# GpSimd normalises from mean and power; Gram of tile 5 and pair 0's mixes moved forward

## The edit

GpSimd's normalising of the odd tiles and of tile 6 computes (x - mean) * power in place of x * power + offset, and waits for its own power instead of VectorE's offset. VectorE no longer makes the offset of pair 3, which nothing reads any more; those of pairs 0 to 2 stay for ScalarE. VectorE finishes both feature halves of pair 0's mix before it begins pair 1's. TensorE takes the Gram of tile 5 between the transposes of pairs 1 and 2.

```diff
             def normalise_odd(p):
 
-                pool.wait_ge(x_shift_ready, p + 1)
+                pool.wait_ge(rstd_ready, p + 1)
                 pool.nop(nofuse=True)
                 t = 2 * p + 1
-                nc.gpsimd.tensor_scalar(xn[:, t, 0:D], x_sb[:, t, :], x_rstd[:, t:t + 1], x_shift[:, t:t + 1],
-                                        ALU.mult, ALU.add).then_inc(xn_odd_ready, 1)
+                nc.gpsimd.tensor_scalar(xn[:, t, 0:D], x_sb[:, t, :], x_mv[:, t, 0:1], x_rstd[:, t:t + 1],
+                                        ALU.subtract, ALU.mult).then_inc(xn_odd_ready, 1)
 
             def normalise_last():
 
                 t = TILES - 2
-                nc.gpsimd.tensor_scalar(xn[:, t, 0:D], x_sb[:, t, :], x_rstd[:, t:t + 1], x_shift[:, t:t + 1],
-                                        ALU.mult, ALU.add).then_inc(xn_odd_ready, 1)
+                nc.gpsimd.tensor_scalar(xn[:, t, 0:D], x_sb[:, t, :], x_mv[:, t, 0:1], x_rstd[:, t:t + 1],
+                                        ALU.subtract, ALU.mult).then_inc(xn_odd_ready, 1)
@@ VectorE's order
             mix_left(0, 0, 1)
             mix_left(0, 1, 1)
-            x_offset(3)
             mix_right(0, 0, 1)
+            mix_right(0, 1, 1)
             mix_left(1, 0, 1)
-            mix_right(0, 1, 1)
             mix_right(1, 0, 1)
@@ TensorE's order
             gram_tile(3)
             gram_tile(2)
             transposes(1)
+            gram_tile(5)
             transposes(2)
             gram_tile(4)
-            gram_tile(5)
             hidden(0, 0, 1)
             transposes(3)
```

## The program it belongs to

```python
def _layernorm(x, axis=-1, eps=1e-05):
    m = jnp.mean(x, axis=axis, keepdims=True)
    v = jnp.var(x, axis=axis, keepdims=True)
    return (x - m) / jnp.sqrt(v + eps)

def attn(x, ...):                      # x (8, 1024, 256), 32 heads of 8
    q, k, v = split(x @ Wqkv_w.T + Wqkv_b)
    a = einsum('bthd,bshd->bhts', q, k)          # no softmax
    ctx = einsum('bhts,bshd->bthd', a, v)
    # normalised for each head over tokens and its 8 features, gn_w, gn_b
    return ctx @ out_w.T + out_b

def ffn(x, ...):
    xp = pad(x)                                   # over tokens
    x_mixed = k[0] * xp[:, :-2] + k[1] * xp[:, 1:-1] + k[2] * xp[:, 2:]
    h = einsum('bsd,pdm->bspm', x_mixed, W1) + b1           # 9 paths of 64
    stacked = einsum('bspm,pmd->bspd', h, W2) + b2
    idx = argmax(tanh(x_mixed @ Wo1 + bo1) @ Wo2 + bo2)     # one path for each token
    return layernorm(x + stacked[idx], gamma, beta)

xn = _layernorm(x)
out = x + attn(xn, ...) + ffn(xn, ...)
```

## The kernel as it stood

| | before |
|---|---|
| measured time | 69.78 us, median of 2 runs (69.57 to 69.99) |
| the profiled execution: its time; span of its slowest core | 69.72 us; 67.9 us |
| TensorE busy in the span (core 1) | 62.0 us, 91% |
| VectorE, ScalarE, GpSimd busy | 52.2, 37.7, 27.0 us |
| TensorE busy in 14.5 to 21 and 21 to 55 us, all cores | 6.50 of 6.50 and 34.00 of 34.00 us |
| granted TensorE clock up to 55 us, all cores | 1.00 |

### One profiled run, no edit

The page is one execution under the profiler, slowest core; times in us unless marked ns, Lnnn a source line. Parts: engine busy times, 40 slices in busy tenths (PEclk is TensorE's granted clock), DMA queues, the critical chain, the costliest instruction groups (busy, mean ns, idle before and its releaser), DMA issues.

```text
span 67.9 us, 1150 instructions; the slowest of 8 cores (66.7 to 67.9 us)
## 1 busy us (share of the span) xinstructions
PE 62.0 (91%) x377; PEld 51.6 (76%) x377; DVE 52.2 (77%) x153; ACT 37.7 (55%) x67; POOL 27.0 (40%) x33
## 2 busy tenths in 40 slices
PE   3999597999999999999999999999999999999900
PEld 1333595978989874599889787999999999899800
DVE  4447398899999947984586999598989998735940
ACT  0440369998858499696993296999165005220000
POOL 3104757730000009607193059379499440030400
PEclk9999999999999999999999999999999999999996
DMA  0696307999899300000000000000000000900044
GB/s 0 195 192 164 111 9 232 281 194 277 289 291 381 145 0 10 0 0 0 0 5 0 0 0 0 10 0 0 0 0 0 0 0 3 315 0 0 5 146 163
DMA packets 3014, 5.80 MB, mean 85 GB/s; under 512 B 432, under 2 KB 2480, under 8 KB 2880
## 3 DMA queue, kind: packets, MB, share of 16 engines
q1 hardware_dynamic: 2400, 5.13, 25.1%
q10 hardware_dynamic: 576, 0.52, 3.0%
q0 software_dynamic: 32, 0.07, 1.3%
HBM read 4.68 MB, written 1.05 MB: 84 GB/s over the span
## 4 chain that ended last, share of the span: by engine, by line
PE 70%; DMA 18%; DVE 4%; ACTq 1%; issue 1%; DVEq 1%
PE ps_bank L946 24%; PE ps_bank L1029 13%; DMA x_sb<-x 10%; DMA w_sb<-w 8%; PE ps_bank L1118 5%; PE ps_bank L1010 4%; PE ps_bank L1013 3%; PE ps_bank L1016 3%; PE ps_bank L960 3%; PE ps_bank L1043 2%; PE ps_bank L990 2%; DVE x_sb L826 1%; PE ps_bank L1134 1%; PE ps_bank L1129 1%; DVE u L815 1%; PE ps_bank L1102 1%
## 5 line engine op out<-in xcount | busy, mean ns | idle before, releaser
L307 POOL TENSOR_TENSOR hm_lo<-hm,hm_hi 128x512 fp32r<-128x512 f32 (+1 forms) x10 | 13.7, 1383 | 9.1 <-ACT hm_hi L420 9.0
L946 PE MATMUL ps_bank<-w_hi,hm_hi 128*128 128x256 f32 x40 | 11.6, 294 | 0.1
L1029 PE MATMUL ps_bank<-xm,w_sb 128*128 128x256 f32 x40 | 9.8, 384 | 0.1
L946 PE MATMUL ps_bank<-w_lo,hm_hi 128*128 128x256 f32 x32 | 9.0, 281 | 0.0
L946 PE MATMUL ps_bank<-w_hi,hm_lo 128*128 128x256 f32 x32 | 9.0, 281 | 0.0
L665 DVE SCALAR_TENSOR_TENSOR hm<-chosen,late_sb,ps_bank 128x512 f32<-128x512 bf16 (+1 forms) x10 | 7.0, 741 | 1.4 <-ACT chosen L388 1.3
L946 PEld LDWEIGHTS ps_bank<-w_hi,hm_hi 128*128 128x128 f32 x40 | 7.6, 189 | 0.7 <-POOL hm_lo L307 0.3
L1029 PEld LDWEIGHTS ps_bank<-xm,w_sb 128*128 128x128 f32 x40 | 7.2, 190 | 1.1 <-DMA w_sb<-w 0.3
L312 POOL TENSOR_TENSOR w_lo<-w_sb,w_hi 128x256 fp32r<-128x256 f32 x4 | 2.8, 724 | 11.3 <-ACT w_last L408 11.3
L990 PE MATMUL ps_bank<-xn 128*128 128x257 f32 (+1 forms) x32 | 6.2, 331 | 0.7 <-POOL xn L293 0.7
L1187 PE MATMUL ps_bank<-warm 128*128 128x512 bf16 x16 | 5.7, 533 | 1.2 <-DVE warm L833 1.2
(11 more groups left out here) (134 smaller groups left out, 145.9 us busy)
## 6 DMA issues: line engine op xcount, KB each, us to landing
w_sb<-w SPq DMA_DIRECT2D x2, 640.0 KB, 9.5
attn_w_sb<-attn_w SPq DMA_DIRECT2D x1, 1280.0 KB, 10.3
late_sb<-late SPq DMA_DIRECT2D x1, 896.0 KB, 12.5
out<-x_sb SPq DMA_DIRECT2D x3, 256.0 KB, 2.2
x_sb<-x ACTq DMA_DIRECT2D x4, 128.0 KB, 5.7
x_sb<-x SPq DMA_DIRECT2D x4, 128.0 KB, 5.4
out<-x_sb SPq DMA_DIRECT2D x2, 128.0 KB, 2.1
early_sb<-early POOLq DMA_DIRECT2D x1, 73.0 KB, 6.3
```

The source lines that it names most:

```text
L307: nc.gpsimd.tensor_tensor(hm_lo[g][0:r, j, :], hm[0:r, j, :], hm_hi[g][0:r, j, :].bitcast(F32), ALU.subtract).then_inc(hm_lo_ready, 1)
L946: return mm(ps, lhs, rhs, start=False, stop=False, skip_group_check=True)
L1029: last = mm(ps_h[n][:, toks], w1_sb[:, c, chunk(j)], xm[:, c, GT * g + PT * first:GT * g + PT * (first + pairs)], start=(c == 0), stop=(c ...
```

## Expected

TensorE was taken to set the time from 13.8 us on; of some 0.6 us by which the first FFN product could start earlier, 0.2 to 0.3 would show: 69.78 less 0.25, about 69.5 us (68.9 to 70.0 in 8 of 10).

## Timing with the edit

Slower: a run takes 11.3% more time than it did.

| | before | changed | ratio, 95% interval |
|---|---|---|---|
| first measurement | 69.97 us (69.57 to 70.38) | 77.77 us (77.26 to 78.25) | 1.113, 1.107 to 1.119 |
| second, all cores of the changed kernel at full clock | 69.72 us (69.49 to 70.19, and one of 76.40) | 71.75 us (71.47 to 71.93) | 1.028, 1.024 to 1.032 |

The change makes the kernel slower.

What follows compares the result with a forecast made beforehand.

Steps and rivals of the forecast that it cites:

- TensorE sets the time from its first FFN product on: TensorE, from 13.8 us on: sets the time, as the table shows it busy for all of 14.5 to 55 us.
- nothing but the start of this product can shift the end: First FFN product on TensorE: only an earlier start should shift the end; TensorE ready for it 0.5 to 0.75 us earlier.
- the wait for VectorE's offset goes away: GpSimd ahead of tile 1: 0.38 us idle for VectorE's offset; with its own power last, the tile is ready about 0.36 us earlier.
- GpSimd's operation itself stays as long: GpSimd's odd tiles: no separate duration for the new operation; tile 1 about 0.36 us earlier, tile 5 ready by about 11.1 us.
- The sum: Ahead of the first FFN product: tile 1 about 0.36 us earlier, plus tile 5's Gram fitted into a 0.48 us gap.
- The strongest way to a slower time: Tile 5's Gram delays pair 2's transposes by about 0.2 us where w1 is late; evictions and mixes follow, 70.1 us.
- w1 eats up most of the gain on the late cores: First FFN product: w1's load is untouched; cores 1 and 2, the longest, have 0.1 us or less to gain.

## Afterwards

### Why the prediction was wrong

The forecast was 69.5 us, a little faster. The change measured 77.77 us at first, against 69.97; with TensorE's clock kept on all cores it measured 71.75 against 69.72 us. The main cause of the loss that belongs to the change is the subtraction in GpSimd's new operation: it takes 1.23 us on a 128x256 tile where product and sum took 0.56, tile 6 comes late, and TensorE idles up to 1.22 us ahead of pair 3's transposes. With `subtract` replaced by `add`, and nothing else, the kernel took 69.06 and 69.60 us against 71.20 to 71.49; with the new form alone in the old kernel it took 71.70 against 69.58.

- **That TensorE sets the time from its first FFN product on: right; that nothing but the start of this product can shift the end: wrong.** From the slowest core before to the slowest of the second measurement, that product starts 0.61 us later, the transposes of pair 3 behind it 1.90 us, the FFN's second half 1.93 us, and the time is 2.03 us longer. What is lost by the transposes comes out whole, and 1.29 us of it are lost behind the first product, nearly all of it in the wait for tile 6, which the forecast left out of its paths.
- **That the wait for VectorE's offset goes away: right, half as large.** GpSimd's idle time ahead of an odd tile fell from 0.38 to 0.19 us, as its own power also reaches it only after a pause; the prediction counted 0.36.
- **That GpSimd's operation itself stays as long: wrong, and the step that failed.** The sum put tile 1 about 0.36 us earlier and had tile 5 ready at 11.1 us, both with the old 0.56 us for the new operation. The rows of before hold a time for product and sum only, and none for subtraction and product. (Its profile does have a subtraction of one 128x256 tile from another on GpSimd, at 0.72 us: another operation, which gave no warning.) With 1.23 to 1.84 us a tile, tile 5 was ready at 11.7 us on a core where the Gram could have begun at 11.2. From the slowest core before to the slowest of the second measurement, tile 6 was ready at 16.60 instead of 14.22 us. Tiles 1, 5, 7 and 6 all lie on the chain that ended last there (1.23, 1.23, 1.84 and 1.35 us, against 0.56, 0.56, 0.65 and 0.96), so the excess adds up and lands on the last.
- **That it is the order that could do harm: wrong.** The strongest way to a slower time was tile 5's Gram holding up pair 2's transposes, at 70.1 us. The two orders alone measured 0.997 of the time before (0.994 to 1.001).
- **That w1 eats up most of the gain on the late cores: right, as far as the runs show.** With the subtraction replaced by an addition, the longest core of one execution was ready for the first FFN product and waited 0.58 us for w1.
- **The clock.** Some 6 us of the first 77.77 are a granted clock of 0.81 on pairs of cores from about 21 us on. The same changed kernel kept its clock in ten later executions, and the kernel before lost it in six of seven executions beside the last four of these (75.18 to 75.75 us). So the fall does not need the slow operation, and what sets it off is open.

The time of the slow operation is also a matter of what VectorE does. With seven GpSimd operations into a scratch tile behind tile 6 of the old kernel, (x - mean) * power took 2.21 us while VectorE subtracted one SBUF tile from another, and 1.23 us beside VectorE's small operations; x * power + offset took 0.95 us beside the mixes against 0.56 before them. The Trainium skill, page "GPSIMD Engine Reference", section "Key points", says that GpSimd shares its SBUF interfaces with VectorE, with contention with VectorE's instructions that have two SBUF inputs. The trace agrees in that the longest times stand beside such instructions, though not each of them costs: on core 4 of the changed kernel tile 5 took 1.23 us with VectorE mixing for 0.75 us of it. The rule does not explain the quiet 1.23 against 0.57 us, which the choice of the operation alone makes.

### What to carry to other kernels

When a change replaces one arithmetic form by another that is equal on paper, the new form's duration is a term of the sum of its own: if no row of the profile has that operation on that engine, measure it first, in a stretch where the engine is idle. In this operation on GpSimd, subtraction cost over twice what addition did; adding a negated mean would keep the shape of the change, at one more small operation on VectorE, which was not tried. Taking 0.2 us of waiting out of a chain is worth little if it puts a slower operation into each of the chain's links.

### What the runs showed of the hardware

GpSimd's operation with two columns of numbers depends on which arithmetic it does: 0.57 us for x * power + mean and 1.23 us for (x - mean) * power, one behind the other on the same 128x256 tile. With an addition, neither the order of the two steps nor the place of the column made such a difference: (x + mean) * power took 0.56 us.
